# Ranks and one-hot place rows made chunk by chunk inside attention, low weight parts made at its end in K's place, and a table with two numbers a slot

**Profile.** One profiled execution on the slowest core, in us unless ns is written; L12 is line 12 of the kernel. 1 busy time (PEld: TensorE's weight loads), 2 busy tenths in 40 slices (PEclk: granted clock), 3 DMA queues, 4 the chain that ended last, 5 costly groups with the idle time before them and its releaser, 6 DMA issues.

```text
span 434.4 us, 7823 instructions
## 1 busy us (share of the span) xinstructions
PE 362.3 (83%) x2210; PEld 272.0 (63%) x2210; DVE 259.9 (60%) x770; ACT 207.1 (48%) x440; POOL 275.1 (63%) x321
## 2 busy tenths in 40 slices
PE   5687999999988893154999999999999999999700
PEld 2232546645646672042888888888888888888600
DVE  3588787787887653994545445445445454444155
ACT  2763454464326434580555555555555555455400
POOL 3698789787684561595366676666766766666400
PEclk9889999999999985565999999999999999999955
DMA  5506301110221111001011111111111111111089
GB/s 160 163 1 175 124 26 48 26 46 28 73 74 31 45 49 28 22 0 32 25 45 50 44 50 49 45 50 46 49 49 44 51 50 37 50 44 50 25 268 317
DMA packets 26966, 28.15 MB, mean 65 GB/s; under 512 B 3680, under 2 KB 21472, under 8 KB 26928
## 3 DMA queue, kind: packets, MB, share of 16 engines
q1 hardware_dynamic: 21536, 17.48, 13.7%
q0 software_dynamic: 4544, 9.39, 7.8%
q10 hardware_dynamic: 848, 0.80, 0.7%
HBM read 18.71 MB, written 8.95 MB: 64 GB/s over the span
## 4 chain that ended last, share of the span: by engine, by line
PE 67%; DVE 9%; POOL 7%; DMA 6%; issue 4%; ACT 3%; SPq 2%; ACTq 0%; POOLq 0%; DVEq 0%
PE ps_att L1240 13%; PE ps_fw L1231 7%; PE ps_att L1117 7%; PE ps_pair L1102 6%; PE ps_proj L1044 4%; PE ps_proj L1222 4%; PE ps_pair L1222 4%; PE ps_proj L1223 4%; PE ps_pair L1224 4%; PE ps_pair L1223 4%; PE ps_proj L1224 4%; PE ps_score L1056 3%; DVE attn_mem L950 3%; DMA xn_mem<-token_rows,slot_meta 2%; DMA attn_mem<-parts 2%
## 5 line engine op out<-in xcount | busy, mean ns | idle before, releaser
L508 POOL DMA_INDIRECT parts<-values,slot_meta x71 | 70.0, 986 | 51.6 <-ACT values L686 50.7
L501 POOL DMA_INDIRECT xn_mem<-token_rows,slot_meta x71 | 69.3, 975 | 27.1 <-issue 21.0
L1001 DVE TENSOR_TENSOR soft_b<-soft_a,ps_pair 128x512 f32<-128x512 f32 x71 | 48.8, 687 | 53.4 <-ACT soft_a L673 48.4
L1240 PE MATMUL ps_att<-w_sb,hidT 128*128 x568 | 75.2, 275 | 0.6 <-ACT values L686 0.5
L1240 PEld LDWEIGHTS ps_att<-w_sb,hidT 128*128 128x128 f32 x568 | 69.0, 192 | 0.9 <-issue 0.9
L673 ACT ACTIVATE soft_a<-ps_proj 128x512 f32<-128x512 f32 x71 | 42.5, 598 | 45.2 <-PE ps_proj L1224 45.2
L679 ACT COPY hidT<-ps_fw 128x512 f32<-128x512 f32 x71 | 41.6, 586 | 38.1 <-PE ps_fw L1231 37.9
L981 DVE CAST x_hi<-ps_tr 128x128 fp32r<-128x128 f32 x71 | 20.7, 291 | 51.1 <-PE ps_tr L1207 51.1
L1117 PEld LDWEIGHTS ps_att<-wo_sb,values 128*128 128x128 f32 x320 | 39.9, 199 | 9.9 <-POOL values L428 5.0
L1117 PE MATMUL ps_att<-wo_sb,values 128*128 128x128 f32 x320 | 43.0, 286 | 3.0 <-POOL values L428 3.0
L842 DVE TENSOR_TENSOR values<-ps_pair,attn_mem 128x1024 f32<-128x1024 f32 (+1 forms) x32 | 34.9, 1090 | 13.4 <-PE ps_pair L1102 8.9
(11 more groups left out here) (142 smaller groups left out, 643.7 us busy)
## 6 DMA issues: line engine op xcount, KB each, us to landing
w_raw_mem<-in_w SPq DMA_DIRECT2D x16, 256.0 KB, 3.0
attn_mem<-parts SPq DMA_DIRECT2D x8, 512.0 KB, 7.4
token_rows<-x2n SPq DMA_DIRECT2D x8, 260.0 KB, 3.2
x_tok<-in_x SPq DMA_DIRECT2D x8, 256.0 KB, 3.4
out_y<-x_tok SPq DMA_DIRECT2D x8, 256.0 KB, 5.4
xn_mem<-token_rows,slot_meta POOLq DMA_INDIRECT x71, 2.5
parts<-values,slot_meta POOLq DMA_INDIRECT x71, 2.3
w_raw_mem<-in_conn ACTq DMA_DIRECT2D x1, 504.9 KB, 4.0
```

The lines of the kernel that those rows point to most:

```text
L501: nc.gpsimd.indirect_dma_start(out=xg[r], out_offset=None, in_=token_rows[:, :], in_offset=bass.IndirectOffsetOnAxis(ap=slot_meta[:, s, 0: ...
L508: nc.gpsimd.indirect_dma_start(out=parts[:, :], out_offset=bass.IndirectOffsetOnAxis(ap=slot_meta[:, s, 2:3].bitcast(U32), axis=0), in_=y[ ...
L1001: nc.vector.tensor_tensor(hid[:, r % 2, :], sil[:, r % 2, :], ps_up[r % 2], ALU.mult).then_inc(hid_ready, 1)
L1240: last = nc.tensor.matmul(ps_y[:, 0:D], hidT[:, r % 2, j * P:(j + 1) * P], w2_sb[:, bass.ds(e, 1), j, :].rearrange("p a d -> p (a d)"), st ...
```

**Old kernel.**

| what | value |
|---|---|
| time, median of 3 | 437.33 us |
| profiled execution, its own time | 436.32 us |
| span in its profile | 434.4 us |
| PE busy | 362.3 us (83%) |
| VectorE busy | 259.9 us (60%) |
| ScalarE busy | 207.1 us (48%) |
| GpSimd busy | 275.1 us (63%) |

**Computes.**

```python
# x is 4 x 1024 x 128; all float32
x = x + attn(layernorm(x))          # local attention: 16 heads of 8, window of 7 positions,
                                    # softmax times a per-head weight of each place, @ wo.T + bo
t = layernorm(x)                    # 4096 tokens
logits = t @ gate_w + gate_b        # 8 experts
top_w, top_idx = top_k(softmax(logits), 2)
top_w = top_w / top_w.sum()
h = silu(t @ w1[e]) * (t @ w3[e])   # 128 -> 512, for the two chosen experts
x = x + sum_k top_w[k] * (h @ w2[e])
```

**Modification.** The change moves the routing's per-chunk parts into the chunk pipeline. For each chunk, `choices` marks the two experts, `rank` on TensorE sums how many tokens of each expert lie ahead (with a running `carry`), `places` on VectorE splits that rank into tile and row, and ScalarE makes two sets of 128 x 128 one-hot matrices, one scaled by the token's mark and one by its tile. After the last chunk only the experts' first slots are added, `tile_hot` is made by 8 instructions with one number a slot, and 128 matmuls with 71 columns build the table. The instructions that read the table are fewer. The low weight parts `w_lo` no longer have memory of their own: K, Q and the products lie first in `attn_mem`, and once the last scores are done w1 and w3 are loaded there a second time (4 transfers of 1 MB), and GpSimd makes `w_lo` in place during the drain steps. The stage lists of all engines are in another order; output projection unit 4 is done one step later. A load of one constant falls away. GpSimd and VectorE make no row one-hots any more.

```diff
+        EARLY = KV + (3 + WIN) * CH
+        keysT, valsT = (attn_mem[:, a:a + KV].rearrange("p (b l) -> p b l", b=KEEP) for a in (0, EARLY))
...
-        w_lo = sb("w_lo", [P, K, E, F], F32R)
+        assert K * E * F <= EARLY
+        w_lo_raw = attn_mem[:, 0:K * E * F].rearrange("p (k e f) -> p k e f", k=K, e=E)
+        w_lo = attn_mem[:, 0:K * E * F].bitcast(F32R).rearrange("p (k e f) -> p k e f", k=K, e=E)
...
+                if c == 2:
+                    sp.wait_ge(scored, 2 * NC)
+                    for q in range(4):
+                        es = slice(q % 2 * (E // 2), (q % 2 + 1) * (E // 2))
+                        sp.dma_start(w_lo_raw[:, q // 2, es, :], (w1, w3)[q // 2][es].rearrange("e p f -> p e f")).then_inc(lo_loaded[q], 16)
...
-            def split_w(c, m):
-                n = 2 * c + m
-                pool.wait_ge(w_hi_ready, n + 1)
-                nc.gpsimd.tensor_tensor(w_lo[:, m, c, :], w_raw[:, n % 4, :], w_hi[:, m, c, :].bitcast(F32),
+            def split_lo(q, j):
+                if q >= 4:
+                    return
+                if j == 0:
+                    pool.wait_ge(lo_loaded[q], 16)
+                    pool.wait_ge(w_hi_ready, 2 * E)
+                m, e = q // 2, q % 2 * (E // 2) + j
+                nc.gpsimd.tensor_tensor(w_lo[:, m, e, :], w_lo_raw[:, m, e, :], w_hi[:, m, e, :].bitcast(F32),
                                         ALU.subtract).then_inc(w_split, 1)
...
-            pool.wait_ge(places_ready, 1)
-            for g in range(GROUPS):
-                if PART_BY[g] == "pool":
...
+            def gaps(c, k):
+                if k == 0:
+                    act.wait_ge(places_ready, c + 1)
+                    if c:
+                        act.wait_ge(part_hot_ready, c)
+                for n in range(k * NT, (k + 1) * NT):
+                    last = nc.scalar.activation(gap_to[:, n, :], iota16[:], ACT.Abs, scale=-1.0, bias=place[:, c, 1, n:n + 1])
+                last.then_inc(gap_to_ready, 1)
+            def mark_hots(c):
+                act.wait_ge(gap_to_ready, K * (c + 1))
+                for k in range(K):
+                    ns = slice(k * NT, (k + 1) * NT)
+                    nc.scalar.activation(part_hot[:, c, 0, ns, :], gap_to[:, ns, :], ACT.Relu, scale=own_mark[:, 0, k:k + 1], bias=own_mark[:, 1, k:k + 1])
+            def tile_hots(c):
+                for t in range(NT):
+                    tile = c * NT + t
+                    last = nc.scalar.activation(part_hot[:, c, 1, t::NT, :], gap_to[:, t::NT, :], ACT.Relu, scale=-float(tile), bias=iota[:, tile:tile + 1])
+                last.then_inc(part_hot_ready, 1)
...
-            act.wait_ge(places_ready, 1)
-            done = 0
-            for g in range(GROUPS):
-                if PART_BY[g] == "act":
...
+                link(nc.vector.tensor_tensor(chosen[:, c].rearrange("p (k t) e -> p k t e", k=K),
+                                             iota[:, 0:E].rearrange("p (a b e) -> p a b e", a=1, b=1).to_broadcast([P, K, NT, E]),
+                                             best_at[:, :, 0:K].rearrange("p t (k a) -> p k t a", a=1).to_broadcast([P, K, NT, E]), ALU.is_equal))
+                if c:
+                    dve.wait_ge(ranks_done, c)
+                nc.vector.tensor_tensor(either[:], chosen[:, c, 0:NT], chosen[:, c, NT:], ALU.add).then_inc(choices_made, 1)
+            def places(c):
+                dve.wait_ge(ranks_done, c + 1)
+                if c < NC - 1:
+                    if c:
+                        dve.wait_ge(carry_ready, c)
+                    link(nc.vector.tensor_reduce(taken[:], either[:].rearrange("p t e -> p e t"), AX.X, ALU.add))
+                    if c:
+                        nc.vector.tensor_tensor(carry[:], carry[:], taken[:], ALU.add).then_inc(carry_ready, 1)
+                    else:
+                        nc.vector.tensor_copy(carry[:], taken[:]).then_inc(carry_ready, 1)
+                link(nc.vector.tensor_tensor(ranked[:].rearrange("p (k t) e -> p k t e", k=K), chosen[:, c].rearrange("p (k t) e -> p k t e", k=K),
+                                             ps_rank.rearrange("p (a t e) -> p a t e", a=1, e=E).to_broadcast([P, K, NT, E]), ALU.mult))
+                nc.vector.engine_nop().then_inc(ranks_read, 1)
+                link(nc.vector.tensor_reduce(rank_of[:], ranked[:], AX.X, ALU.add))
+                link(nc.vector.tensor_copy(place_i[:, 0], rank_of[:]))
+                nc.vector.tensor_scalar(place_i[:, 1], place_i[:, 0], P.bit_length() - 1, None, ALU.arith_shift_right)
+                link(nc.vector.tensor_scalar(place_i[:, 2], place_i[:, 0], P - 1, None, ALU.bitwise_and))
+                nc.vector.tensor_copy(place[:, c], place_i[:, 1:3]).then_inc(places_ready, 1)
...
             dve.wait_ge(counted, 1)
-            flat = "p e t -> p (e t)"
-            before, count = (ps_count[:, j * E * TILES:(j + 1) * E * TILES].rearrange("p (e t) -> p e t", e=E) for j in range(2))
-            link(nc.vector.tensor_tensor_scan(upto.rearrange(flat), reset[:].rearrange(flat), count.rearrange(flat), 0.0, ALU.mult, ALU.add))
-            nc.vector.tensor_tensor(ahead, upto, count, ALU.subtract)
-            link(nc.vector.tensor_scalar(need_i[:], upto[:, :, TILES - 1], float(P - 1), None, ALU.add))
+            link(nc.vector.tensor_scalar(need_i[:], ps_count[:, 0:E], float(P - 1), None, ALU.add))
             link(nc.vector.tensor_scalar(need_i[:], need_i[:], P.bit_length() - 1, None, ALU.arith_shift_right))
             link(nc.vector.tensor_copy(need[:], need_i[:]))
-            link(nc.vector.tensor_tensor_scan(need_upto[:], reset[:, 1, 1:1 + E], need[:], 0.0, ALU.mult, ALU.add))
-            nc.vector.tensor_tensor(begin[:], need_upto[:], need[:], ALU.subtract)
...
-            for g in range(GROUPS):
-                for n in range(g * G, (g + 1) * G):
-                    k, t = divmod(n, TILES)
-                    if PART_BY[g] == "dve":
-                        nc.vector.tensor_scalar(part_hot[:, n, :], iota16[:], slot_part[:, k, t:t + 1], None, ALU.is_equal)
-                    last = nc.vector.tensor_scalar(tile_hot[:, n, 0, :], iota16[:, 0:SLOTS], slot_tile[:, k, t:t + 1], float(n + 1),
-                                                   ALU.is_equal, ALU.mult)
-                link(last)
-                ns = slice(g * G, (g + 1) * G)
-                nc.vector.tensor_scalar(tile_hot[:, ns, 1, :], tile_hot[:, ns, 0, :], 1.0, own, ALU.min, ALU.mult).then_inc(hots_ready, 1)
...
+            link(nc.vector.tensor_tensor_scan(need_upto[:], ones[:], need[:], 0.0, ALU.mult, ALU.add))
+            link(nc.vector.tensor_tensor(begin[:], need_upto[:], need[:], ALU.subtract))
+            link(nc.vector.tensor_tensor(place_of, chosen[:].rearrange("p c n e -> p (c n) e"),
+                                         begin[:].rearrange("p (a e) -> p a e", a=1).to_broadcast([P, K * TILES, E]), ALU.mult))
+            link(nc.vector.tensor_reduce(in_tile[:], place_of, AX.X, ALU.add))
+            dve.wait_ge(places_ready, NC)
+            link(nc.vector.tensor_tensor(slot_tile[:], in_tile[:].rearrange("p (c n) -> p c n", c=NC), place[:, :, 0, :], ALU.add))
+            for c in range(NC):
+                nc.vector.tensor_tensor(tile_hot[:, c], iota16[:, 0:SLOTS].rearrange("p (a s) -> p a s", a=1).to_broadcast([P, K * NT, SLOTS]),
+                                        slot_tile[:, c].rearrange("p (n a) -> p n a", a=1).to_broadcast([P, K * NT, SLOTS]), ALU.is_equal).then_inc(hots_ready, 1)
...
+            dve.wait_ge(table_done, 1)
+            mark, tile = ps_count[:, 0:SLOTS], ps_count[:, SLOTS:2 * SLOTS]
+            nc.vector.tensor_scalar(second, mark, float(P), None, ALU.is_gt)
+            nc.vector.tensor_scalar(plain, tile, float(P), None, ALU.mult)
+            link(nc.vector.engine_nop())
+            link(nc.vector.tensor_tensor(plain, plain, mark, ALU.add))
+            link(nc.vector.scalar_tensor_tensor(out=slot_meta[:, :, 0], in0=second, scalar=-float(P), in1=plain, op0=ALU.mult, op1=ALU.add))
+            nc.vector.engine_nop().then_inc(table_read, 1)
...
+                    if c > LAG:
+                        pe.wait_ge(ranks_read, c - LAG)
...
+            def rank(c):
+                pe.wait_ge(choices_made, c + 1)
+                if c:
+                    pe.wait_ge(carry_ready, c)
+                    pe.wait_ge(ranks_read, c)
+                pe.wait_ge(pv_ready, min(len(PAIRS) * (c + LAG) + 3, len(PAIRS) * NC))
+                upper, every = (count_w16[:, j, :] for j in range(2))
+                if c == NC - 1:
+                    pe.wait_ge(scoresT_ready, NC)
+                    nc.tensor.matmul(ps_count[:, 0:E], every, carry[:], start=True, stop=False)
+                    for t in range(NT):
+                        last = nc.tensor.matmul(ps_count[:, 0:E], every, either[:, t, :], start=False, stop=(t == NT - 1))
+                    last.then_inc(counted, 1)
```

(188 more changed lines are left out.)

198 lines of the change are left out of this document (72 added, 126 removed).

**Outcome.** Slower: a run takes 1.6% more time than it did.

The changed kernel took 445.52 us (median of 4 runs, 442.46 to 448.74) beside 437.47 us (4 runs, 435.84 to 438.44) of the kernel before: a ratio of 1.0157, 95% interval 1.0102 to 1.0213. The forecast was 430.0 us.

What follows compares the result with a forecast made beforehand. It took VectorE to pace the serial routing stretch and TensorE to limit attention; 437.3 - 7.4 (table) - 1.0 (reading) + 1.0 (net cost) gave about 430.0 us, 8 times in 10 between 423.5 and 436.0.

Steps and rivals of the forecast that it cites:

- Ranks and row one-hots leave the serial stretch, and the table ends earlier in it: Between attention and the first expert tile: VectorE keeps fewer instructions, so the table ends near 189 instead of 196.4 us: 7.4 us saved.
- The 128 matmuls, taken at about 11 us: Table building on TensorE: 14 to 17 us at 110 to 134 ns each, about 11 if the clock rises after the first few.
- the 4.8 us that the forecast put: Serial stretch: counts start at 172.72 us, the first slot one-hot comes near 177.5, about 1.5 us earlier than before.
- A shorter reading of the table: After the table matmuls: reading it takes about five instructions instead of nine, 1 us more saved.
- Small matmuls for the ranks: Each chunk in attention: five small matmuls, about 0.5 us on the limiting TensorE, 2 to 3 us in the full steps.
- In the drain the weight subtractions fit on GpSimd: GpSimd loses its weight subtractions in attention's full steps, which gives some time back; in the drain they fit.
- The net cost inside attention is about 1 us: Attention steps: added TensorE, ScalarE and VectorE work against GpSimd's lost subtractions, net cost about 1 us.
- The strongest way to the other side: Pair matmuls wait for VectorE's rank read, 4 MB delay row stores: 1.5 us lost in each of eight steps, 440 us.
- ScalarE has room for 5 us a chunk: Attention: ScalarE gets 14 instructions a chunk, about 5 us, and is busy only 20.31 of 40 us from 60 to 100.

**Why the prediction was wrong.**

The forecast was 430 us, 7 us faster, with a range of 423.5 to 436.0 us; the kernel took 445.5 us, 8 us slower.

**The main cause: two 256 KB weight loads stood right behind 4 MB in one queue.** The loads of w1 and w3 for the high parts are issued in the loop that also stores the rows. The change put into that loop, ahead of the last four of them, a wait for the last scores and four loads of 1 MB. The next two small loads landed 12.9 and 10.2 us after their issue instead of about 3.8, and ScalarE, which works in order, stood 5.64 us for the first of them with the last chunk's softmax behind it. TensorE then lacked work (busy 4.45 of 8 us from 144 to 152 us), and its granted clock was 0.57 from 152 to 160 us. With the last four small loads issued ahead of the 4 MB, and nothing else changed, ScalarE did not wait, the clock stayed at 1.00 in that stretch, and the kernel took 0.9938 of the time before (0.9904 to 0.9972), where the changed kernel beside it took 1.0152 (1.0046 to 1.0258). That is about 9 us, and the sign of the result. How the 9 us divide between the wait and the clock behind it is not shown.

The steps of the prediction, one by one:

- *Ranks and row one-hots leave the serial stretch, and the table ends earlier in it: 7.4 us saved.* Right, and too small: from the first count to the table's end it takes 14.4 instead of 23.7 us, 9.3 us less. Two sizes inside it were off, in opposite directions. The 128 matmuls, taken at about 11 us, took 6.76 us, 53 ns each, at a granted clock of 0.50 (the lower level, 1.2 GHz) until 203 us and of 1.00 after it: the estimate used the recorded 134 ns of a weight load as the pace. And the slot one-hots started 6.8 us after the first count, not the 4.8 us that the forecast put (177.5 less 172.7), for the slow instructions on VectorE named below.
- *A shorter reading of the table: 1 us.* Right in kind, 1.4 us measured: 5.5 instead of 6.9 us from the table's end to the expert tile on the chain.
- *Small matmuls for the ranks: 0.5 us a chunk.* Too large: five take 0.2 us (156.56 to 156.79 us). The full steps do lag, by 4.4 us at the residual addition of chunk 3; but 3.3 of these are there at chunk 0 (59.13 against 55.82 us), long before the first rank matmul at 103.4 us. The fifth output unit was moved behind the next chunk's pair matmuls, which may be the reason; no run tested it.
- *In the drain the weight subtractions fit on GpSimd.* This step failed twice. They fit in GpSimd's time, but not beside VectorE: three instructions of the last `places` took 0.72, 1.19 and 1.12 us, against 0.17 us each with the subtractions done earlier in attention, 2.5 us on the path, with 1.7 and 2.6 us more in the two chunks ahead of it. And the data that they need come by the 4 MB.
- *The net cost inside attention is about 1 us.* This is the term that failed: counting started 18.2 us later. About 6 to 7 us of that went with the order of the loads (with the small ones ahead of the 4 MB counting started 11.8 us later than before), and 10.6 us were there even with no second load of weights at all. The strongest way to the other side did name the 4 MB and a time of 440 us, but looked at the row stores behind them, and at a loss in each of the eight steps. No engine waited for a row store in this kernel's trace; for a small weight load, issued in the same loop, ScalarE did. The list of transfers in the queue had to be read line by line against who waits for each.
- *ScalarE has room for 5 us a chunk.* It was read from a stretch that the new work does not touch: from 60 to 100 us ScalarE is busy 20.53 of 40 us in the changed kernel too, and its first one-hot comes at 109.1 us. From 104 to 178 us there was still room, 48.95 of 74 us busy against 28.56 before. From 178 to 200 us it was busy 21.24 of 22 us, with the last chunk's layer norm and gate among its one-hots; from the last residual to the counts it took 16.0 instead of 12.3 us. Putting the one-hots last in each drain step did not mend this: the kernel took 1.0389 of the time before, and 1.0130 against 0.9945 once the loads were early. How much of this is the order's and how much a lower granted clock (0.875 to 0.892 on average in the first of the two) is not shown. So the part of the loss that is shown lies in the loads and in GpSimd.

With the routing moved, the low parts subtracted as before (and left out of the result for lack of memory) and nothing loaded twice, the kernel took 0.9864 of the time before (0.9779 to 0.9950), about 431.5 us. That is near the 430 us forecast for the whole, but by two errors that cancel, which is luck: from the first count to the first expert tile it saved 12.8 us, where 8.4 were forecast, and attention ended 10.6 us later, where 1 was. Beside this kernel the move of the low parts costs about 13 us, of which the order of the loads is about 9. The rest is within the intervals of these times (0.9864 and 0.9938 overlap); the traces put 2.5 us of it on the three slow instructions. How much ScalarE's added work or the 4 MB themselves cost stays open.

Part of the late end of attention is TensorE's clock without any queue behind it. Between the residual additions of chunks 4 and 5 lie 14.9 us before and 20.2 us after. It is 20.2 us too in the profile of the kernel with the small loads just ahead of the 4 MB, and in that of the kernel that loads nothing twice; in both the granted clock is 0.59 from 136 to 144 us. It is 17.05 us with the loads ahead of the wait as well, where the clock is 1.00. So about 3 us go with the lower clock, and come without the 4 MB; why it fell there in some profiled executions and not in others is open.

**What to carry to other kernels.**

Before a large transfer is put into a queue, list the transfers that follow it there and who waits for each: a small load issued right behind 4 MB landed only when the 4 MB had (12.9 us instead of 3.8), and an engine that works in order passes its stall on to all that stands behind. Issue the small, awaited ones first; here that took two moved lines and gave back about 9 us. And free time of an engine is not enough to move work into: look also at what the other engines do beside it in that stretch, and read the room from the stretch where the new work will run: here that began at 103 us, behind the window that was read.

**What the runs showed of the hardware that was not expected.**

- VectorE's casts and shifts of 8 to 16 elements took 0.17 us alone and up to 1.19 us beside GpSimd's subtractions of 1.24 us each, while the reductions between them kept their 0.21 us. The Trainium skill, page "SBUF — State Buffer", section "Who interferes with whom", says that copies, casts and tensor_scalar in two-port mode share a port pair with GpSimd, that whoever comes first holds it for the whole instruction, and that a tensor_reduce never contends. The trace agrees in both.
- Two 256 KB loads took 12.9 and 10.2 us behind 4 MB on the same queue, while 379 to 405 GB/s were moved (138 to 148 us). The Trainium skill, page "DMA: Bandwidth & Descriptors", section "Two DMAs through the same engine are not ordered", says that descriptors within one queue of one engine start in order; this trace agrees with it: 4 MB at about 390 GB/s are 10.8 us, so the loads' time is about that of the bytes ahead of them.
- 128 matmuls with 128 x 128 bf16 weights of their own and 71 columns ran at 53 ns each, and at 59 ns each while the granted clock was 0.50 (75 of them in 4.44 us, up to 203 us), though a weight load is recorded with 124 ns on average: the recorded length of an overlapped weight load is not its pace.
